# The low part of the probabilities in a two-engine split: two key tiles on GpSimd and two on VectorE, in place of one and three

### What is the reference?

```python
def _L0_xattn_ref(q, k, v, gamma):
    ...
    qk = jnp.einsum('bhdq,bhdl->bhql', qh, kh) * scale
    sm = jax.nn.softmax(qk, axis=-1)
    ret = jnp.einsum('bhql,bhdl->bhdq', sm, vh)
    ret = ret.reshape(B, Dv, Lq)
    return gamma * ret
...
x = _layernorm(x + _L0_xattn_ref(x, ctx_2048, ctx_2048, L0_xattn_gamma), axis=-1)
```

### Which lines change?

`Attention` takes a number of key tiles for GpSimd, one by default and two in the cross attention. GpSimd then waits for the second `p_hi` tile in place of the first, and takes columns 0 to 1024 of `p_lo` in place of 0 to 512; VectorE takes 1024 to 2048 in place of 512 to 2048. The other two attentions keep one tile.

```diff
-    def __init__(self, units, key_tiles, keys, dv, scale, causal, rows, shift_row):
+    def __init__(self, units, key_tiles, keys, dv, scale, causal, rows, shift_row, pool_tiles=1):
...
+        self.pool_tiles, self.pool_width = pool_tiles, self.offset[pool_tiles]
...
-                nc.vector.tensor_tensor(p_lo[j][0:kmax, BANK:], p_exp[j][0:kmax, BANK:], p_hi[j][0:kmax, BANK:], ALU.subtract
+                at = slice(cfg.pool_width, cfg.width)
+                nc.vector.tensor_tensor(p_lo[j][0:kmax, at], p_exp[j][0:kmax, at], p_hi[j][0:kmax, at], ALU.subtract
                                         ).then_inc(p_done, 1)
...
-                    pool.wait_ge(exp_done, KT * n + 1 + CREDIT_S)
+                    at = slice(0, cfg.pool_width)
+                    pool.wait_ge(exp_done, KT * n + cfg.pool_tiles + CREDIT_S)
                     pool.wait_ge(pv_done, n + 1)
-                    nc.gpsimd.tensor_tensor(p_lo[j][0:kmax, 0:BANK], p_exp[j][0:kmax, 0:BANK], p_hi[j][0:kmax, 0:BANK],
+                    nc.gpsimd.tensor_tensor(p_lo[j][0:kmax, at], p_exp[j][0:kmax, at], p_hi[j][0:kmax, at],
                                             ALU.subtract).then_inc(first_done, 1)
...
-        cfg = Attention(NB, [P] * TB, S, DH, DH ** -0.5, False, (P, DH + 1), DH + 1)
+        cfg = Attention(NB, [P] * TB, S, DH, DH ** -0.5, False, (P, DH + 1), DH + 1, pool_tiles=2)
```

### What does the profiler show before the change?

One profiled execution on the slowest core, in us unless ns is written; L12 is line 12 of the kernel. 1 busy time (PEld: TensorE's weight loads), 2 busy tenths in 40 slices (PEclk: granted clock), 3 DMA queues, 4 the chain that ended last, 5 costly groups with the idle time before them and its releaser, 6 DMA issues. The chain is left out here.

```text
span 2992.6 us, 44439 instructions
## 1 busy us (share of the span) xinstructions
PE 2268.2 (76%) x15813; PEld 1193.0 (40%) x15813; DVE 1592.6 (53%) x2887; ACT 940.5 (31%) x1786; POOL 505.4 (17%) x431
## 2 busy tenths in 40 slices
PE   4788887499408973666675493699999999999994
PEld 2455554055304432333343362244444444444441
DVE  4566665588567766465566325444443534454423
ACT  2355546166335542243344221111111111111110
POOL 2111442321100000233233120100100110010002
PEclk9899987599659996777776696799999999999997
DMA  4332330532030002111110402101001010100001
GB/s 98 107 97 70 96 119 30 134 65 44 16 153 1 0 1 73 48 42 32 37 37 19 151 2 85 42 0 42 28 14 42 0 42 0 42 0 0 0 0 56
DMA packets 111743, 139.57 MB, mean 47 GB/s; under 512 B 28017, under 2 KB 79345, under 8 KB 110065
## 3 DMA queue, kind: packets, MB, share of 16 engines
q1 hardware_dynamic: 99312, 116.69, 13.0%
q10 hardware_dynamic: 9216, 12.59, 1.5%
q0 software_dynamic: 3072, 8.41, 0.7%
HBM read 106.46 MB, written 30.85 MB: 46 GB/s over the span
## 5 line engine op out<-in xcount | busy, mean ns | idle before, releaser
L979 PE MATMUL bank<-xt_hi,w 128*128 x2048 | 632.4, 386 | 95.9 <-POOL w L2042 95.9
L1969 DVE SCALAR_TENSOR_TENSOR inner<-bank,gelu 128x512 f32<-128x512 f32 x128 | 88.5, 691 | 595.2 <-PE bank L979 595.2
L979 PE MATMUL bank<-xt_lo,w 128*128 x1024 | 395.2, 386 | 0.0
L979 PEld LDWEIGHTS bank<-xt_hi,w 128*128 128x128 f16 x2048 | 203.2, 99 | 348.8 <-issue 114.8
L1906 PE MATMUL bank<-w,inner_part 128*128 128x512 f16 x1536 | 342.0, 379 | 0.0
L818 ACT ACTIVATE p_exp<-bank 128x512 f32<-128x512 f32 (+4 forms) x512 | 272.0, 531 | 211.2 <-PE bank L718 106.3
L876 DVE TENSOR_REDUCE top<-bank 128x1 f32<-128x512 f32 (+5 forms) x512 | 262.9, 543 | 103.4 <-PE bank L753 96.1
L1936 ACT ACTIVATE gelu<-bank 128x512 f32<-128x512 f32 x128 | 76.4, 597 | 692.0 <-PE bank L979 691.9
L943 POOL TENSOR_TENSOR p_lo<-p_exp,p_hi 128x512 f16<-128x512 f32 (+1 forms) x160 | 189.5, 1184 | 588.0 <-ACT p_hi L818 516.2
L818 ACT ACTIVATE p_hi<-bank 128x512 f16<-128x512 f32 (+4 forms) x512 | 274.5, 537 | 0.0
L2042 POOL TENSOR_TENSOR w<-code,s_lo 128x768 f16 x64 | 114.5, 1810 | 900.7 <-DVE w L2013 900.7
(11 more groups left out here) (220 smaller groups left out, 4050.7 us busy)
## 6 DMA issues: line engine op xcount, KB each, us to landing
q_stack<-qk_parts_hi SPq DMA_DIRECT2D x64, 128.0 KB, 2.3
qk_parts_hi<-qk_part SPq DMA_DIRECT2D x48, 128.0 KB, 1.9
qk_parts_lo<-qk_part SPq DMA_DIRECT2D x48, 128.0 KB, 1.8
raw<-in_x_t SPq DMA_DIRECT2D x16, 256.0 KB, 4.8
k_stack<-qk_parts_hi SPq DMA_DIRECT2D x32, 128.0 KB, 3.0
q_stack<-qk_parts_lo SPq DMA_DIRECT2D x32, 128.0 KB, 2.6
x<-in_x SPq DMA_DIRECT2D x4, 1024.0 KB, 7.6
raw<-in_ctx ACTq DMA_DIRECT2D x16, 256.0 KB, 2.9
```

The lines of the kernel that those rows point to most:

```text
L979: last = nc.tensor.matmul(out, lhs(a, c), rhs(b, c), start=(c == 0 and n == 0), stop=(c == chunks - 1 and n == 2 and not more))
L1969: nc.vector.scalar_tensor_tensor(inner[n % 2][:], core.psum[2 * (n % 2) + 1][:], H_SCALE / W_SCALE, gelu[n % 2][:], ALU.mult, ALU.mult).th ...
```

### What were the times without the change?

| what | us |
|---|---|
| time before, median of 3 runs | 2981.15 (2979.93 to 2984.45) |
| the profiled execution's own time | 2994.45 |
| its span | 2992.6 |
| TensorE busy, of the span | 2268.2 (76%) |
| VectorE busy | 1592.6 (53%) |
| ScalarE busy | 940.5 (31%) |
| GpSimd busy | 505.4 (17%) |

### What was expected?

TensorE was taken to bound the cross attention's full steps (busy 56.49 of 60 us). Half ends 3 us, unit ends 1.7 us and last step 2.4 to 4 us: together 7 to 9 of 2981, so 2974 us, 8 in 10 between 2966 and 2981.

### What happened to the run time?

Run time stayed within half a per cent, down by 0.22%.

| | before | after |
|---|---|---|
| time, median of 22 runs each, us | 2982.11 | 2973.86 |
| span of the profiled execution, us | 2992.6 | 2968.4 |
| VectorE's subtraction in the cross attention, mean of 32, us | 1.756 | 1.325 |
| cross attention in the profile, from VectorE's first memset of the rows of ones to the end of the last addition, us | 253.35 | 242.21 |

The ratio is 0.9978 with a 95% interval of 0.9968 to 0.9988, that is 3.6 to 9.5 us less. The two profiled spans differ by more, 24.2 us. Of that, 15.3 us lie ahead of the cross attention (its first memset stands at 542.57 us before and at 527.25 us after), in code that is the same in both kernels; over the eight profiles of this study that point moved between 527 and 543 us. So a difference of two spans proves nothing here, and the sublayer has to be read by itself.

What follows compares the result with a forecast made beforehand.

Steps and rivals of the forecast that it cites:

- The last step: Last step, without maxima: the subtraction is in the chain itself; eight heads at 0.3 to 0.5 us give 2.4 to 4 us.
- An ordinary head: Ordinary slot of the full steps: 0.58 us off VectorE buys little, because the next slot's scores keep TensorE supplied.
- six half ends: Half ends where the split of the maxima stands behind a subtraction on VectorE: six of eight at 0.5 us, 3 us.
- three unit ends: Unit ends, where TensorE waits for additions that start behind a subtraction: three times 0.58 us, 1.7 us.
- 1.18 us for the shorter subtraction: VectorE's subtraction in the cross attention: falls from 1.76 us for three tiles to about 1.18 us for two.
- what the forecast feared: Most heads: overlapping subtractions stretch GpSimd's to 3.4 us, 0.3 us more in each of 32 heads, 2990 us; slower: chance 0.07.

### Why was the prediction right?

**The main cause.** Moving one tile to GpSimd makes VectorE's subtraction 0.43 us shorter (1.756 to 1.325 us, means of 32). In the full steps, which find maxima and values side by side, that is worth about 0.4 us at nearly every place where TensorE waits for work that stands behind it on VectorE. The last step, which has exponentials and values alone, became 4.73 us shorter (37.24 to 32.51 us): 0.2 us a head came from the shorter subtraction itself, and the larger part from TensorE's clock, which fell less. The kernel went from 2982.11 to 2973.86 us, ratio 0.9978 (0.9968 to 0.9988); 2974 us was forecast, 7 to 9 us of gain. Where the gain lies was forecast rightly. That the sum came out so well is in part luck: the forecast put too much on the subtraction in the last step and nothing on the clock there, and the errors nearly cancel.

**An ordinary head gains nothing in the full steps.** Forecast and, inside a half (four heads), shown: three heads take 16.83 us before and 16.80 us after, because TensorE has the next scores to make meanwhile. Only the first two heads of step 2 are an exception, with 0.5 us together. When VectorE was given a subtraction of unused columns after each signal, so that it was as busy as before while the low part came as early as in the changed kernel, the distance of two half ends was 23.18 us, and the gain was gone (23.03 before, 22.61 after). So it is VectorE's time that counts in these steps, not the readiness of the low part.

**Half ends and unit ends.** A half end is where VectorE splits the maxima of four heads, a unit end where it adds the finished unit to `x`; TensorE waits for both. Forecast were six half ends at 0.5 us and three unit ends at 0.58 us, 4.7 us. Four half ends and two unit ends gave 0.34 to 0.44 us, the first half end of step 2 about 0.9 us and the last unit end 0.05 us; a drop of the clock hides the sixth half end. All full steps together, from the last half end before them to the third unit's additions, can be compared in five profiles that have 7 to 8 us at half clock there: two kernels with one tile took 154.6 and 154.9 us (two tiles in the last unit alone; the kernel before with unused matmuls in the last step), three with two tiles 150.9, 151.2 and 151.4 us, which is 3.6 us less in the mean. The profile of the kernel before itself has 12.9 us at half clock there and took 157.1 us. The mechanism was right, the size too large, mainly because the forecast took 1.18 us for the shorter subtraction, and it took 1.325 us.

**Where those 0.15 us went.** GpSimd's two tiles took 2.124 to 2.139 us in all 32 heads; what the forecast feared, that GpSimd's work stretches and becomes the last that the values wait for, did not happen. It is VectorE that now waits. Where GpSimd had ended before, at 606.17 us, the subtraction at 606.60 us took 1.21 us. Where GpSimd worked until 672.84 us (670.71 + 2.13), the subtraction that began at 672.54 us took 1.38 us and ended 1.08 us after GpSimd; in 28 of the 32 heads it ended just these 1.08 us after GpSimd. In the kernel before it was the other way round: VectorE's subtraction ran from 766.56 to 768.32 us, and GpSimd's, begun at 767.60 us, ended 1.00 us after it and took 1.72 us in place of 1.15. Each time the end of the one that began later hung on the end of the other, as if it had stood until then. The Trainium skill says this in "SBUF — State Buffer", section "SBUF: two separate sides": VectorE instructions with two inputs in SBUF and GpSimd instructions share a pair of ports as an exclusive lock, and whichever starts first keeps it for the whole instruction. By that rule the trace agrees, both ways round.

**The last step.** The forecast gave eight heads 0.3 to 0.5 us each, 2.4 to 4 us, for a shorter subtraction in the chain of each head. Only six of the eight subtractions lie in the step, counted from the third unit's additions, and at full clock the shorter one is worth 0.2 us a head: with TensorE's idle time filled by unused matmuls, four heads took 17.44 us with three tiles on VectorE and 16.62 us with two, and the stretch behind them 4.97 and 4.58 us. That is 1.2 us in all. The rest of the 4.73 us, about 3.5 us (an estimate: the difference), is TensorE's clock. The step ran at a mean granted clock of 0.77 before and 0.88 after. The same four heads took 20.09 us in the kernel before, at half clock for 6.8 us of them, so the low clock cost 2.65 us there; the changed kernel ran them at full clock, in 16.62 us with unused matmuls or without. With GpSimd's two tiles, but VectorE's subtraction kept as wide as before (1.85 us), the step took 32.40 us at 0.96, though TensorE's matmuls waited 5.6 us for the low part there and 5.7 us before. So the step named in the forecast, a subtraction in the chain, was there and smaller than said, and a loss that the forecast did not name, the low clock of this step, made up for it.

**Part by part.** With two tiles on GpSimd in the last unit alone the kernel took 2977.27 us (ratio 0.9984, 0.9971 to 0.9997) and the last step 32.14 us; with two tiles in the first three units alone 2975.77 us (0.9981, 0.9969 to 0.9994) and 37.38 us; the kernel before took 2980.53 us beside both. About 3.6 us in the full steps and 4.7 us in the last make 8.3 us, against 8.25 us between the medians. The two profiles of before and after show more, 11.1 us for the whole sublayer, mainly because the clock was low for longer in the full steps of the one before.

**What stays open.** Why the clock fell less. That it did rests on two traces of each form of the last step (0.77 twice, 0.88 and 0.89). Why it stayed up in the kernel with the wide subtraction, with the same sum of waits spread over six waits in place of three, was not tested. Nor was the start of the step: TensorE comes there from its wait for the unit's additions, 2.5 us before and 2.1 us after, and the clock then stood at half for 6 to 7 us in the kernel before, for 3 to 4 us in the changed one, and not at all with the wide subtraction, where that wait was 2.6 us.

### What carries over to other kernels?

Work taken from an engine counts once for each wait that stands behind it, and not for each instruction: here four shorter instructions bought back the length of one. When two engines share a way to memory, look for which of them begins first; moving work can turn the wait round, and here the shortened instruction gave some of its gain back, 0.15 of 0.58 us. Where TensorE waits a little in every round, compare the granted clock of the stretch before pricing the wait, since the clock can cost more than the wait itself: here 2.65 us in four heads, where the longer wait cost 0.82 us.

### What did the runs show of the hardware?

The granted clock of a stretch did not follow the sum of the waits: in the last step 5.7 us of waits came with 0.77 and 5.6 us with 0.96. Two kernels with the same last step gave the same form of it to 0.14 us and the same clock of 0.77 (37.24 and 37.38 us), two others 0.88 and 0.89 (32.51 and 32.14 us). In the full steps the same code was less regular: after the first unit's additions the clock stood at half for 6.8 us in the kernel before and not at all in the two other kernels with one tile there, which had 3.4 us after the second unit's. In the four heads compared above, 6.8 us at half clock cost 2.65 us. It stood at one of two levels, 1.2 or 2.4 GHz, in every microsecond that no change fell into; that the ratio has only these two values is also what the Trainium skill says in "TensorE: Matmul & The Clock Gate", section "What's actually happening".

Code that is the same in all eight profiles, the sublayer ahead of this one, ended up to 15.3 us apart, which is more than the change is worth.
